# Sink as the initial value of the row maxima, negation by one ScalarE operation, normalisation straight from the weighting bank

### What does this kernel compute?

```python
scores = jnp.einsum('buqh,bkuh->buqk', q, k)
scores = jnp.where(jnp.abs(pos[:, None] - pos[None, :]) <= 128, scores, NEG)
sink_logits = jnp.broadcast_to(sinks[None, :, None, None], (b, H, s, 1))
probs = jax.nn.softmax(jnp.concatenate([scores, sink_logits], axis=-1))
out = jnp.einsum('buqk,bkuh->bquh', probs[..., :-1], v)
s = jnp.einsum('bquh,uhm->bqm', out, Wo) + bo
x = x + s * silu(ffn(xn))          # ffn: fp8-rounded input, linear, bias
```

### Which lines change?

Three parts. (1) The maximum of each row starts from the sink, read per partition from a column of `sink`, in place of a constant; the minimum with the negated sink falls away. (2) Negation moves from VectorE to ScalarE: one operation writes minus the maxima, rounded to the format of the matrix product; the remainder and its rows are dropped, so 4 rows are turned for each tile and not 8. The sink's exponential takes the rounded value, with the sink as the bias, which makes four operations for a pair of tiles in place of one. ScalarE does the negation at the end of slots 0 and 2. (3) ScalarE's copy of the weighting bank falls away, and VectorE normalises from the bank. It does so at the end of the slot in place of the start of the next one; TensorE's next weighting waits for the normalisation where it waited for the copy.

```diff
-NR = 2 * GROUP
+NR = GROUP
@@ ScalarE
                 for h in range(GROUP):
                     last = nc.scalar.activation(qT_high[D:D + NR, s % 2, h, pair * 2 * P:(pair + 1) * 2 * P],
-                                                ring[2][0:NR, 0:2 * P], ACT.Copy, scale=own_rows[:, h:h + 1])
+                                                ring[2][0:NR, 0:2 * P], ACT.Copy, scale=ident[0:NR, h:h + 1])
                 last.then_inc(s_max_rows_done, 1)
-                nc.scalar.activation(sink_exp[:, s % 2, 2 * pair:2 * pair + 2, :], sink_arg[:, pair, :, :], ACT.Exp) \
-                    .then_inc(s_sink_done, 1)
+                act.wait_ge(s_neg_done, 2 * s + pair + 1)
+                for h in range(GROUP):
+                    col = s % KV * GROUP + h
+                    last = nc.scalar.activation(sink_exp[:, s % 2, 2 * pair:2 * pair + 2, h],
+                                                neg_parts[:, pair, :, h].bitcast(F32), ACT.Exp,
+                                                bias=sink[:, col:col + 1])
+                last.then_inc(s_sink_done, 1)
+            def negated(s, pair):
+                act.wait_ge(s_max_done, TILES * GROUP * s + 2 * GROUP * (pair + 1))
+                upto(act, s_max_turned_pe, 2 * s + pair - 1)
+                nc.scalar.activation(neg_parts[:, pair, :, :], row_max[:, pair, :, :], ACT.Copy, scale=-1.0) \
+                    .then_inc(s_neg_done, 1)
-            def pv_out(c, q):
-                i = TILES * c + q
-                act.wait_ge(s_pv_pe, i + 1)
-                upto(act, s_norm_done, i - 1)
-                nc.scalar.activation(o_raw[:, q % 2, :], pv_bank[:, 0:GROUP * DV], ACT.Copy).then_inc(s_pv_done, 1)
...
-                    if real(back(it, q, 1)[0]):
-                        pv_out(*back(it, q, 1))
+                    if q == 0 and real(it):
+                        negated(it, 1)
+                    if q == 2 and real(b):
+                        negated(b, 0)
@@ VectorE
+                col = b % KV * GROUP + h
                 nc.vector.tensor_tensor_reduce(junk[:, h % 2, 0:cols], ring[h % 2][:, 0:cols], mask[:, m0:m0 + cols],
-                                               1.0, LOWEST, ALU.add, ALU.max,
+                                               1.0, sink[:, col:col + 1], ALU.add, ALU.max,
                                                row_max[:, q // 2, q % 2, h:h + 1]).then_inc(s_max_done, 1)
-            def negated(s, pair):
-                g, i = s % KV, 2 * s + pair
-                dve.wait_ge(s_max_done, TILES * GROUP * s + 2 * GROUP * (pair + 1))
-                upto(dve, s_sink_done, i - 1)
-                n_s = neg_sink[:, g * GROUP:(g + 1) * GROUP].rearrange("p (a h) -> p a h", a=1) \
-                    .broadcast_to([P, 2, GROUP])
-                nc.vector.scalar_tensor_tensor(neg_max[:, :, :], row_max[:, pair, :, :], -1.0, n_s, ALU.mult, ALU.min) \
-                    .then_inc(s_small_self, 1)
-                dve.wait_ge(s_small_self, i + 1)
-                parts = neg_parts[:, pair, :, :].rearrange("p t (h w) -> p t h w", w=2)
-                nc.vector.tensor_copy(parts[:, :, :, 0], neg_max[:, :, :]).then_inc(s_mh_done, 1)
-                nc.vector.tensor_tensor(sink_arg[:, pair, :, :], neg_max[:, :, :], n_s, ALU.subtract)
-                dve.wait_ge(s_mh_done, i + 1)
-                nc.vector.tensor_tensor(parts[:, :, :, 1], neg_max[:, :, :], parts[:, :, :, 0].bitcast(F32),
-                                        ALU.subtract).then_inc(s_neg_done, 1)
             def normalised(c, q):
                 i = TILES * c + q
                 dve.wait_ge(s_sink_done, 2 * c + q // 2 + 1)
-                dve.wait_ge(s_pv_done, i + 1)
-                raw = o_raw[:, q % 2, :].rearrange("p (h d) -> p h d", h=GROUP)
-                nc.vector.tensor_tensor(den[:, :], raw[:, :, D], sink_exp[:, c % 2, q, :], ALU.add) \
+                dve.wait_ge(s_pv_pe, i + 1)
+                nc.vector.tensor_tensor(den[:, :], pv[:, :, D], sink_exp[:, c % 2, q, :], ALU.add) \
                     .then_inc(s_norm_self, 1)
...
-                nc.vector.tensor_tensor(o_norm[:, :, :], raw[:, :, 0:D],
+                nc.vector.tensor_tensor(o_norm[:, :, :], pv[:, :, 0:D],
                                         rden[:, :].rearrange("p (h a) -> p h a", a=1).broadcast_to([P, GROUP, D]),
                                         ALU.mult).then_inc(s_norm_done, 1)
...
-                    if real(back(it, q, 2)[0]):
-                        normalised(*back(it, q, 2))
                     if real(r):
                         maximum(r, tile, 0)
...
                     if real(back(it, q, 2)[0]):
                         o_low(*back(it, q, 2))
-                    if q == 0 and real(it):
-                        negated(it, 1)
-                    if q == 2 and real(b):
-                        negated(b, 0)
+                    if real(back(it, q, 1)[0]):
+                        normalised(*back(it, q, 1))
@@ TensorE, before the first head of a tile is weighed
-                    upto(pe, s_pv_done, TILES * c + q)
+                    upto(pe, s_norm_done, TILES * c + q)
```

More of the change, by code:

```diff
@@ L164, in gated_window_attention @@
         sin = sb("sin", [P, SEQ], F32)
-        neg_sink = sb("neg_sink", [P, HEADS], F32)
+        sink = sb("sink", [P, HEADS], F32)
         scale_w = sb("scale_w", [P, 1], F32)
@@ L210, in gated_window_attention @@
         neg_parts = sb("neg_parts", [P, 2, 2, NR], F32R)
-        own_rows = sb("own_rows", [NR, GROUP], F32)
-        o_raw = sb("o_raw", [P, 2, GROUP * DV], F32)
         junk = sb("junk", [P, 2, 3 * P], BF16)
         row_max = sb("row_max", [P, 2, 2, GROUP], F32)
-        neg_max = sb("neg_max", [P, 2, GROUP], F32)
-        sink_arg = sb("sink_arg", [P, 2, 2, GROUP], F32)
         sink_exp = sb("sink_exp", [P, 2, TILES, GROUP], F32)
@@ L240, in gated_window_attention @@
         s_id_ready = sem("id_ready")
-        s_rows_self = sem("rows_self")
-        s_pv_done = sem("pv_done")
         s_ones_ready = sem("ones_ready")
@@ L262, in gated_window_attention @@
         s_inv_ready = sem("inv_ready")
-        s_sink_negated = sem("sink_negated")
         s_quant_self = sem("quant_self")
@@ L304, in gated_window_attention @@
         s_max_done = sem("max_done")
-        s_small_self = sem("small_self")
-        s_mh_done = sem("mh_done")
         s_neg_done = sem("neg_done")
@@ L324, in gated_window_attention @@
         consts = [(q_bias[:, :], b_q), (k_bias[:, :], b_k), (cos[:, :], rope_cos), (sin[:, :], rope_sin),
-                  (v_bias[:, :], b_v.partition_broadcast(P)), (neg_sink[:, :], sinks.partition_broadcast(P)),
+                  (v_bias[:, :], b_v.partition_broadcast(P)), (sink[:, :], sinks.partition_broadcast(P)),
                   (scale_w[:, :], w_scale.partition_broadcast(P)), (ffn_bias[:, :], b_ffn.partition_broadcast(P)),
@@ L457, in _ @@
             nc.gpsimd.memset(ones[:, :], 1.0).then_inc(s_ones_ready, 1)
-            nc.gpsimd.memset(own_rows[:, :], 1.0).then_inc(s_id_memset, 1)
-            pool.wait_ge(s_id_memset, 6)
+            pool.wait_ge(s_id_memset, 5)
             nc.gpsimd.affine_select(out=ident[:, :], in_=ident[:, :], compare_op=ALU.not_equal, fill=1.0, base=0,
                                     pattern=[[-1, P]], channel_multiplier=1).then_inc(s_id_ready, 1)
[L463 to L467, removed]
             nc.gpsimd.affine_select(out=mask[:, 0:P], in_=mask[:, 0:P], compare_op=ALU.is_ge, fill=MASKED, base=0,
@@ L592, in chunk_high @@
                 nc.scalar.activation(chunks[n][1], staged(n), ACT.Copy).then_inc(s_w_hi_done, 1)
-            act.wait_ge(s_id_ready, 4)
+            act.wait_ge(s_id_ready, 3)
             nc.scalar.activation(ident_b[:, :], ident[:, :], ACT.Copy).then_inc(s_id_ready, 1)
@@ L1016, in _ @@
             dve.wait_ge(s_const_in, 16 * len(consts))
-            nc.vector.tensor_scalar(neg_sink[:, :], neg_sink[:, :], -1.0, None, ALU.mult).then_inc(s_sink_negated, 1)
             dve.wait_ge(s_x_odd_got, 16)
@@ L1024, in _ @@
             measure(1)
-            dve.wait_ge(s_sink_negated, 1)
             for it in range(-2, STEPS + 1):
@@ L1304, in step @@
                         out_project(*c3)
-            pe.wait_ge(s_id_ready, 6)
+            pe.wait_ge(s_id_ready, 5)
             pe.wait_ge(s_ones_ready, 2)
```

### What does the profiler show before the change?

How to read it: one execution, slowest core, us unless ns; L and a number is a source line. 1 busy time by engine, 2 the same in 40 slices (tenths; PEclk the granted TensorE clock), 3 DMA queues, 4 the chain that set the end, 5 groups by cost and what they waited for, 6 DMA issues and landing times.

```text
span 2008.1 us, 34413 instructions
## 1 busy us (share of the span) xinstructions
PE 1776.9 (88%) x11139; PEld 1549.0 (77%) x11139; DVE 1333.6 (66%) x4156; ACT 976.7 (49%) x2149; POOL 1029.4 (51%) x1022
## 2 busy tenths in 40 slices
PE   2378998999899898999989999899989999899998
PEld 1167887888788787878878788788878878788887
DVE  7647666666766766675766766666776676666664
ACT  2235554455544554454544555444554455445544
POOL 3426545555545654554555644555564564455451
PEclk7579998999999998998989999899999999899989
DMA  4532433443343334344334243344334333424430
GB/s 159 114 72 55 83 71 58 90 86 66 61 87 72 77 71 69 66 84 81 70 61 84 57 90 72 56 93 77 74 62 87 72 75 74 74 51 85 90 61 23
DMA packets 79682, 150.92 MB, mean 75 GB/s; under 512 B 12688, under 2 KB 28816, under 8 KB 75408
## 3 DMA queue, kind: packets, MB, share of 16 engines
q1 hardware_dynamic: 79504, 148.71, 37.7%
HBM read 18.64 MB, written 4.19 MB: 11 GB/s over the span
## 4 chain that ended last, share of the span: by engine, by line
PE 69%; DVE 14%; issue 8%; POOL 3%; ACT 1%; DMA 0%; SPq 0%; DVEq 0%; POOLq 0%
PE pv_bank L1155 20%; PE ring L1063 12%; PE ring L1116 11%; PE acc L1178 9%; PE score L1139 6%; PE score L1141 6%; DVE junk L870 4%; PE ring L1165 2%; PE ring L1072 2%; DVE neg_max L881 2%; DVE neg_parts L885 1%; PE ring L1053 1%; DVE den L897 1%; ACT stage L624 1%; DVE oT_lo L909 1%
## 5 line engine op out<-in xcount | busy, mean ns | idle before, releaser
L870 DVE CUSTOM_DVE_ANT_0 junk<-ring,mask 128x384 bf16<-128x384 f32 (+1 forms) x1024 | 488.5, 484 | 535.7 <-PE ring L1116 526.0
L1155 PEld LDWEIGHTS pv_bank<-v,stage 128*128 128x128 f32 x5120 | 733.7, 202 | 25.7 <-issue 9.6
L1155 PE MATMUL pv_bank<-v,stage 128*128 128x65 f32 x5120 | 727.0, 275 | 8.3 <-ACT o_raw L673 8.2
L545 POOL TENSOR_SCALAR_AFFINE_SELECT stage<-stage 128x512 f32<-128x512 f32 x384 | 249.7, 664 | 733.3 <-ACT stage L624 733.2
L1116 PE MATMUL ring<-kT_high,qT_full 128*128 128x384 f32 (+1 forms) x1024 | 402.4, 394 | 111.9 <-DVE row_max L870 98.2
L624 ACT ACTIVATE stage<-score 128x512 f32<-128x512 f32 x640 | 354.9, 595 | 243.8 <-PE score L1141 243.4
L1116 PEld LDWEIGHTS ring<-kT_high,qT_full 128*128 128x128 f32 x1024 | 202.4, 198 | 195.4 <-DVE row_max L870 157.3
L1139 PE MATMUL score<-qT_full,kT_high 128*128 128x512 f32 x640 | 270.6, 423 | 0.0
L1141 PE MATMUL score<-qT_high,kT_low 72*128 72x512 f32 x640 | 260.4, 407 | 0.0
L666 ACT ACTIVATE oT_hi<-ring 128x256 fp32r<-128x256 f32 x256 | 98.2, 384 | 305.4 <-PE ring L1165 305.4
L657 ACT ACTIVATE qT_high<-ring,own_rows 8x256 fp32r<-8x256 f32 x512 | 196.4, 452 | 38.4 <-PE ring L1094 35.8
(11 more groups left out here) (122 smaller groups left out, 2795.2 us busy)
## 6 DMA issues: line engine op xcount, KB each, us to landing
qT_high<-qT_full SPq DMA_DIRECT2D x64, 512.0 KB, 4.5
qT_full<-q_first SPq DMA_DIRECT2D x64, 256.0 KB, 4.2
qT_full<-q_first_hi SPq DMA_DIRECT2D x64, 256.0 KB, 5.4
qT_full<-q_second SPq DMA_DIRECT2D x64, 256.0 KB, 4.1
qT_full<-q_second_hi SPq DMA_DIRECT2D x64, 256.0 KB, 5.3
kT_high<-k_first_hi SPq DMA_DIRECT2D x128, 64.0 KB, 3.1
kT_high<-k_second_hi SPq DMA_DIRECT2D x128, 64.0 KB, 3.0
x_res<-in_x SPq DMA_DIRECT2D x11, 512.0 KB, 6.1
```

The lines of the kernel that those rows point to most:

```text
L545: nc.gpsimd.affine_select(out=pr, in_=pr, compare_op=ALU.is_ge, fill=0.0, base=0, pattern=[[0, GROUP], [sign, P]], channel_multiplier=-sign) \
L870: nc.vector.tensor_tensor_reduce(junk[:, h % 2, 0:cols], ring[h % 2][:, 0:cols], mask[:, m0:m0 + cols], 1.0, LOWEST, ALU.add, ALU.max, row ...
L1155: last = nc.tensor.matmul(pv[:, h, :], prob[:, q % 2 * 3 + n, h * P:(h + 1) * P], v[:, slot, k, :], start=(n == 0), stop=(n == len(BLOCKS[ ...
```

### What were the times without the change?

| | |
|---|---|
| time, median of 3 runs | 2020.69 us (2020.36 to 2031.73) |
| profiled execution: time, span | 2009.86 us, 2008.1 us |
| mean granted TensorE clock | 0.925 of full speed |
| PE busy | 1776.9 us (88%) |
| DVE (VectorE) busy | 1333.6 us (66%) |
| ACT (ScalarE) busy | 976.7 us (49%) |
| POOL (GpSimd) busy | 1029.4 us (51%) |
| chain that ended last | PE 69%, DVE 14%, issue 8%, POOL 3%, ACT 1% |

### Faster or slower?

Run time went down by 4.5%.

The changed kernel takes 1930.7 us (median of 4 runs, 1920.6 to 1936.5) against 2020.5 us before: a ratio of 0.955, 95% interval 0.9515 to 0.9593, so about 90 us less. The profiled execution took 1925.06 us with a span of 1923.3 us, where that of before took 2009.86 us and had 2008.1 us.

A forecast was written before the change was run, and what follows sets the result against it. The prediction took TensorE, busy 88% of the span, to bound the kernel, with only its waits to give back. Turn 35 plus row maxima 30 minus weighting 10 made 55 us, so 2021 - 55 = 1966 us, range 1925 to 2002 us.

The forecast's parts named there:

- The wait before the turn of the maxima: TensorE's wait before turning the maxima: one short ScalarE operation replaces VectorE's chain of about 1.4 us, saving about 35 of 49.6 us.
- The waits for row maxima: TensorE's score rows waiting for a row maximum: these waits fall by about 30 of 98.2 us.
- The weighting, now behind three VectorE operations: TensorE's weighting waits for about 1 us of VectorE operations, against one ScalarE copy of 387 ns: 10 us given back.
- The concern, with its worst case of 2046 us: Late VectorE holds the weighting bank, ScalarE waits for maxima: 0.35 us per tile lost, about 2046 us; slower had chance 0.06.
- VectorE gets about 160 us lighter, ScalarE stays level: Engine loads: VectorE sheds about 160 us; ScalarE loses 99 us of copies but gains 128 negations and 384 sink exponentials.
- The multiplication: VectorE's multiplication in the normalisation, 612 ns from SBUF: reading PSUM, like a 420 ns subtraction, should save some 45 us.
- The maximum from a per-partition start: VectorE's row maximum, started per partition: may cost up to 60 ns more each, 61 us over 1024.
- The sum: TensorE's path: 35 + 30 - 10 = 55 us saved, so 2021 - 55 = 1966 us.

### Why was the prediction right in its direction and range, and 35 us short?

The change made the kernel 90 us faster (2020.5 to 1930.7 us, ratio 0.955). The prediction had 1966 us, 55 us less, within 1925 to 2002.

**The main cause.** VectorE's operations on SBUF in the negation and the normalisation were held until GpSimd's running operation ended, for up to 1.15 us each and about 180 us in all; in the changed kernel none of the normalisation's is held. The change takes them off the path by which VectorE hands work back to TensorE: the four negation operations go away, and the normalisation reads its matrix from PSUM. Four such operations put back on the changed kernel, with results that nobody waits for, took it to 2039.4 us. With the same four reading one operand from PSUM it took 1948.7 us; VectorE's busy time differed by 88.7 us between the two for these four, and the time by 90.6 us. So of the 109 us that the four cost on SBUF, the hold-up is 91 us and the operations themselves are 18 us. That is shown for the negation; for the normalisation on SBUF it is argued from the held-up durations.

**Neither half works alone.** Sink and negation alone, with the copy kept, took 2012.8 us; the normalisation from the bank alone, with the negation kept on VectorE, took 2036.8 us. Their effects, 8 us less and 16 us more, don't add to 90 us less. In the second the weighting bank is released by VectorE, behind the held-up negation: TensorE sat idle for 25.9 us ahead of the weighting, against 8.3 us before and 0.9 us with the whole change. Its idle time in all was still 9.9 us less than before in the profiled execution, so what made this kernel slower is the clock: 0.901 to 0.911 of full speed over ten executions, against 0.913 to 0.937 over 25. In the first the turn's wait fell as in the whole change, but the normalisation on SBUF took 273.4 us in place of 220.2 us, and TensorE's idle time ahead of the score rows rose from 111.9 to 137.1 us. ScalarE was also busy for 89 us more than before, as it had both the copies and the negation, and no run parts that from the hold-up; putting the copy ahead of the negation in its program left the time at 2012.7 us. The prediction added terms as if they were independent, and here they are not.

Point by point:

- *The wait before the turn of the maxima falls by 35 of 49.6 us.* The wait was for VectorE's negation, as the prediction read it: at 788.11 us of the kernel before the turn starts 0.10 us after the last negation operation ends. It fell by 21.9 us, to 27.7 us in only 7 waits, each of 3.95 us. What is left comes from a new order in ScalarE's program, where the negation stands behind the rounding of the keys, which waits for GpSimd. ScalarE in the changed kernel:

```profile
757.68 0.63 ACT L634 ACTIVATE k_first_hi<-k_first 128x512 fp32r<-128x512 f32 x1 [4.66 <-POOL k_second L502]
758.21 0.61 ACT L635 ACTIVATE k_second_hi<-k_second 128x512 fp32r<-128x512 f32 x1
758.73 0.19 ACT L657 ACTIVATE neg_parts<-row_max 128x8 fp32r<-128x8 f32 x1
```

  And TensorE right behind it:

```profile
759.02 0.37 PE L1062 MATMUL ring<-ident_r,neg_parts 128*4 128x128 f32 x2 [3.95 <-issue]
```

  ScalarE idled for 4.66 us before the keys, and TensorE for 3.95 us before the turn; the other six look the same.
- *The waits for row maxima fall by 30 of 98.2 us.* They fell by 23.3 us.
- *The weighting, now behind three VectorE operations, gives back 10 us.* It gave nothing back: 8.2 us of waiting became 0.8 us. The concern, with its worst case of 2046 us, was sound for the normalisation alone (2036.8 us), and wrong for the whole change, where VectorE comes to the normalisation on time.
- *VectorE gets about 160 us lighter, ScalarE stays level.* VectorE became 182 us lighter, and ScalarE was busy for 3.8 us more. The multiplication fell from 612 to 424 ns as forecast.
- *The maximum from a per-partition start costs up to 60 ns more.* It did, 484 to 544 ns. The sum put its cost in time at nothing. With the constant back (and the sink out of the maximum) the kernel took 1903.0 us, so this part costs about 28 us of time for 57.5 us of VectorE.
- *The sum.* It counted waits alone: 55 us. The three waits in fact fell by 52.6 us together, and that they came so near is luck, as the turn and the maxima fell short by 20 us and the weighting was 17 us better than forecast. TensorE's idle time as a whole fell by 43.7 us. The failed step is the missing term: with the same 11139 instructions TensorE was also busy for 41.1 us less, because it ran at half clock for less time. Looked at in stretches of 1 us between 300 and 1880 us, the granted clock fell below 0.75 of full speed 26 times before, for 172 us, and 17 times after, for 96 us. Work at half clock takes twice as long, so these 76 us are an estimated 38 us of busy time. One fall that followed a wait for the negation is shown below; which removed wait took away which fall was not tested.

That fall, in the kernel before. Each row is a stretch of 5 us with the busy times of PE, PEld, DVE, ACT and POOL, the granted clock, the share of DMA and GB/s:

```profile
780.00:785.00 5.00, 5.00 (x38) 4.46 (x37) 4.28 (x13) 1.70 (x4) 4.92 (x5) 1.00 0.02 5
785.00:790.00 5.00, 1.49 (x9) 0.93 (x7) 3.50 (x5) 2.06 (x5) 3.74 (x4) 0.95 0.68 105
790.00:795.00 5.00, 3.52 (x16) 3.33 (x16) 4.90 (x8) 2.60 (x7) 3.85 (x4) 0.50 0.00 0
```

TensorE runs at full clock, is busy for 1.49 of 5 us (this is where the turn waits for the held-up negation), and then gets 0.50 of full speed for the whole of the next 5 us. The Trainium skill, "TensorE: Matmul & The Clock Gate", section "What's actually happening", has just two states, 1.2 and 2.4 GHz, chosen by how busy the array has lately been; the 0.50 and 1.00 of these rows agree.

### What carries over to other kernels?

Ask of each small VectorE operation whether it has all its operands in SBUF while GpSimd is at work, and who waits behind it; a mean of 400 to 600 ns on 8 elements is the sign, and here an operand in PSUM or a move to ScalarE took it away. Letting VectorE release a PSUM bank in place of a ScalarE copy cost 16 us here while the negation ahead of it on VectorE was held up, and was part of the gain of 90 us once that was gone, so such parts should be tried together before one is discarded for losing alone. Where TensorE sets the time, add to the waits that go away what its clock gives back; here that was about as much again (41 us beside 44 us).

### What did the runs show of the hardware that was not expected?

- A hold-up is paid for each operation anew. With GpSimd's operations back to back, three successive VectorE operations on 8 elements each waited for another one and took 1.26, 1.20 and 1.30 us, and the four took 3.79 us from start to end. Three in a row was rare: the third operation was held in 4 of 128 pairs, the first in 70. The reciprocal on 4 elements, also in SBUF, was never held: 177 to 181 ns over 256 of them.
- Reading the start of the maximum from SBUF added about the same to both widths: 550 to 612 ns for 384 columns and 419 to 475 ns for 256.
- Less idle time can go with more time. With the normalisation alone moved to the bank TensorE was idle for 9.9 us less than in the kernel before, and the kernel was slower: its clock fell below 0.75 of full speed 38 times in the stretch where the kernel before had 26, and TensorE was busy for 52.0 us more. Those figures are from its slowest execution (2051.99 us, median 2036.8 us), so they overstate the difference. Why its waits bring more falls was not settled.
